# Language-model tower, one layer: the leaf products are stored to the DRAM scratch straight from VectorE's tile, one number at a time

## The chip, the cores and the metric

The kernel runs on one core of a Trainium2 chip. Its time is the device time of one execution in microseconds (us), here the median of three runs. The core has five engines with queues of their own: TensorE (PE; its weight loads are listed apart as PEld), VectorE (DVE), ScalarE (ACT), GpSimd (POOL) and SyncE (SP), which here only issues DMA transfers. Sixteen DMA engines move the data of all queues.

## The reference, cut to what matters

Token ids (16 sequences of 128) pick rows of an embedding table. Attention with a distance kernel is added, and then a feed-forward part in which each token weighs eight experts by the leaves of a binary tree of depth three:

```python
def _leaf_probs(flat_x, rw, rb):
    leaf = jnp.ones((n_tok, 1))
    for d in range(DEPTH):                       # DEPTH = 3, seven nodes
        off, n = (2 ** d - 1, 2 ** d)
        p = jax.nn.sigmoid(flat_x @ rw[off:off + n].T + rb[off:off + n])
        leaf = (leaf[:, :, None] * jnp.stack([1.0 - p, p], axis=2)).reshape(n_tok, 2 * n)
    return leaf                                  # eight numbers for each token
...
h = jnp.einsum('nd,edh->neh', flat_x, w1) + b1   # 8 experts, 128 -> 512
h = jax.nn.gelu(h, approximate=False)
y = jnp.einsum('neh,ehd->ned', h, w2) + b2       # 512 -> 128
out = jnp.einsum('ned,ne->nd', y, leaf_probs)    # the leaves weigh the experts
```

## The kernel before, in words

The 16 sequences are worked in four groups of four (`GB = 4`, so 512 tokens, `N = 512`). For a group the feed-forward part is 16 units (`U = 16`): each unit is half of one expert's hidden layer. PE makes the hidden values (`up`, three products for each of two tiles, since the operands are split into a high and a low part), ACT applies gelu with the bias (line 521), ACT or DVE rounds the result to its high part (lines 531, 709), DVE subtracts it to get the low part (line 711), and PE multiplies by the second weights into a bank of `y` (`down`, lines 987, 988 and 992). Two banks of `y` are used in turn by even and odd experts. After an expert's two units DVE mixes: `mix(g, e)` (line 721) adds a bias and multiplies by that expert's leaf, as a row spread over all partitions (`leaf_bc`), and POOL adds up the results.

Between the units of one group PE, ACT and DVE work on the attention of the next: `norm_turn`, `keys_queries`, `scores` and so on, each written into a fixed place of the loop over the unit number `s`. The order on each engine is written out by hand, and an engine takes its instructions strictly in that order. Two units are computed ahead: at step `s` PE does `up` of unit `s + 2` and then `down` of unit `s`.

The leaves of a group go this way. PE's router writes the seven logits, DVE adds the bias (`z`), ACT takes a tanh (line 505), and DVE's `leaves(n)` makes `side`, `leaf2` and `leaf3`. `leaf3` has the tokens on the 128 partitions, and 32 numbers on each: eight leaves for each of the four sequences. The mix needs them the other way round, as one row of 512 tokens for each leaf, on every partition. So PE turns `leaf3` (line 931) into a bank of PSUM, as 32 rows of 128; in group 0 DVE copies it to `leaf_t` (line 687, `first_leaves_turned`, between the work on unit 0 and that on unit 1), in the later groups ACT does (line 509, at step 1); SP stores `leaf_t` to a scratch in DRAM (line 352), waits until it has landed, and issues four reads (line 358) that spread two leaf rows each over the 128 partitions. In groups 1 to 3 each of the four also waits for the mixes of the group before, which are over by then. Behind them SP issues the output store of the group before.

`mix(g, 0)` waits for the first of these reads. `down(g, 4)` on PE, the first unit that writes that bank of `y` again, waits for `mix(g, 0)`:

```python
if kp == 0 and e != 1 and (g > 0 or e >= 2):
    pe.wait_ge(mixed, g * E + e - 1)
```

The other products of this stage, `leaf3` itself among them, stay in SBUF; the last expert of the last group reads its leaf from `leaf3` directly.

Of the kernel before, what the change touches and what calls it, by code (L numbers as in the profile page):

```python
# [6 lines left out]
def bass_lm_tower_kernel(  # L7
# [28 lines left out]
    P = 128  # L36
# [15 lines left out]
    LAM_MIN = 0.001  # L52
    GAP = 176
    ROWS = NODES + E + E * KT
# [8 lines left out]
    with ctx:  # L63
        def sb(name, shape, dt=f32):
            return ctx.enter_context(nc.sbuf_tensor(name, shape, dt))
# [44 lines left out]
        leaf3 = sb("leaf3", [P, 4, 2, GB])  # L110
        leaf_t = sb("leaf_t", [E * GB, S])

# [81 lines left out]
        leaf3_ready = sem("leaf3_ready")  # L194
        leaf_turned = sem("leaf_turned")
        leaf_t_ready = sem("leaf_t_ready")
        leaf_stored = sem("leaf_stored")
# [135 lines left out]
        def _(sp):  # L333
# [16 lines left out]
            def spread_leaves(n):  # L350
                sp.wait_ge(leaf_t_ready, n + 1)
                sp.dma_start(leaf_d[n, :, :].rearrange("e (b t) -> (e b) t", b=GB), leaf_t[:, :]).then_inc(leaf_stored, 16)
                sp.wait_ge(leaf_stored, 16 * n + 16)
                for j in range(E // 2):
                    if n > 0:
                        sp.wait_ge(mixed, (n - 1) * E + 2 * j + 2)
                    src = leaf_d[n:n + 1, 2 * j:2 * j + 2, :].rearrange("a e t -> a (e t)")
                    sp.dma_start(leaf_bc[:, 2 * j:2 * j + 2, :].rearrange("p e t -> p (e t)"),
                                 src.to_broadcast([P, 2 * N])).then_inc(leaf_spread[j], 16)
# [92 lines left out]
        def _(act):  # L452
# [53 lines left out]

            def leaves_turned(n):
                act.wait_ge(leaf_turned, n + 1)
                nc.scalar.activation(leaf_t[:, :], pa[0][0:E * GB, 0:S], ACT.Copy).then_inc(leaf_t_ready, 1)

            def gelu(g, u):
# [53 lines left out]
            for g in range(G):  # L565
                n = g + 1
                for s in range(U):
                    c = whole(n) if n < G else None
                    if c and s == 14:
                        expert_input(c)  # L570
                    ahead = (g, s + 2) if s + 2 < U else (n, s + 2 - U)
                    if ahead[0] < G:
                        gelu(*ahead)
                    if s == 1 and g > 0:
                        leaves_turned(g)
                    if ahead[0] < G:
                        high(*ahead)
                    if c:
                        if s == 2:
                            turned(c)  # L580
                        if s == 3:
                            keys(c)
                            query_squares(*c.pairs[0])
                            values(*c.pairs[0])
                        if s == 4:
                            query_squares(*c.pairs[1])
                            values(*c.pairs[1])
                        if s == 6:
                            softmax(c)
                        if s == 13:  # L590
                            input_high(c)
                        if s == 15:
                            router_tanh(n)
                    if g == 0 and s in later_tiles:
                        weights_high(later_tiles[s])
# [4 lines left out]
        def _(dve):  # L600
# [83 lines left out]

            def first_leaves_turned():
                dve.wait_ge(leaf_turned, 1)
                dve.tensor_copy(leaf_t[:, :], pa[0][0:E * GB, 0:S]).then_inc(leaf_t_ready, 1)

            def leaves(n):
# [5 lines left out]
                                  side[:, :, 1:3, :], ALU.mult).then_inc(leaf2_ready, 1)  # L695
                dve.wait_ge(leaf2_ready, n + 1)
                dve.tensor_tensor(leaf3[:, :, :, :].rearrange("p i j b -> p b i j"),
                                  leaf2[:, :, :, :].rearrange("p b i j -> p b (i j)").unsqueeze(3).to_broadcast([P, GB, 4, 2]),
# [98 lines left out]
            leaves(0)  # L797
            first_leaves_turned()
            split(0, 1)
# [66 lines left out]
        def _(pe):  # L866
# [7 lines left out]
            def norm_turn(k, c):  # L874
                pe.wait_ge(ln_done[k], c.turn)
                if k == 0 and c.group > 0:
                    pe.wait_ge(leaf_t_ready, c.group)
                bank, done = ((c.xn_bank, xn_turned), (c.x_bank, x_turned))[k]
# [44 lines left out]
            def router(n):  # L923
# [3 lines left out]
                last.then_inc(router_done, 1)  # L927

            def leaf_turn(n):
                pe.wait_ge(leaf3_ready, n + 1)  # L930
                turn(pa[0][0:E * GB, 0:P], leaf3[:, :, :, :].rearrange("p i j b -> p (i j b)"),
                     ident[:, :]).then_inc(leaf_turned, 1)

# [127 lines left out]
            for g in range(G):  # L1061
                n = g + 1
                for s in range(U):
# [5 lines left out]
                    elif c:  # L1069
                        up(n, s + 2 - U)  # L1070
                    if s == 1 and g > 0:
                        leaf_turn(g)
                    if c:
# [11 lines left out]
                    if s != U - 2 and not token_wise(g, s):  # L1085
                        down(g, s)
                    if s == 0 and g == 0:
                        leaf_turn(g)
                    if s == 1 and g > 0:
# [39 lines left out]
```

## Time and profile before

| | us |
|---|---|
| time, median of three runs (lowest, highest) | 227.49 (227.06, 227.96) |
| the profiled execution's own time | 227.49 |
| its span, first to last instruction | 225.7 |
| PE busy | 214.8 (95%) |
| PE weight loads busy | 176.7 (78%) |
| DVE busy | 176.6 (78%) |
| ACT busy | 166.7 (74%) |
| POOL busy | 91.5 (41%) |
| share of PE in the chain that ended last | 88% |
| `leaf_scratch` store, issue to landing (median of 4, 16 KB each) | 1.4 |
| `leaf_bc` spreads, issue to landing (median of 16, 512 KB each) | 5.4 |

The span is the profiled execution from its first to its last instruction; the remaining time lies around it. A busy share says how full an engine is over the whole span, not whether it sets the end. PE ran at a granted clock of 1.000 of full speed throughout.

### The profile page before, as it was taken

The page shows a single profiled execution, that of the slowest core. Times are in us where ns is not written, and L with a number is a line of the kernel's source. Part 1 is how long each engine was busy: PE and PEld are TensorE (multiplying, and loading weights), DVE is VectorE, ACT ScalarE, POOL GpSimd, SP SyncE. Part 2 cuts the span into 40 slices and gives each one's busy share as a digit, 9 for nine tenths or more (in the row PEclk, how much of TensorE's full clock was granted, in tenths as well). Part 3 has the DMA queues.
Part 4 walks back from the last instruction along what each step waited for, and adds up shares of the span by engine and source line. Part 5 has one row for each costly group of instructions (what it writes and reads, how often), then busy time and mean ns, then how long its engine had stood idle before and what let it go on. Part 6 is the DMA issues. An engine that isn't in the chain of part 4 may idle for free.

```text
span 225.7 us, 3081 instructions
## 1 busy us (share of the span) xinstructions
PE 214.8 (95%) x1045; PEld 176.7 (78%) x1045; DVE 176.6 (78%) x327; ACT 166.7 (74%) x253; POOL 91.5 (41%) x71
## 2 busy tenths in 40 slices
PE   0998899999999999999999999999999999999995
PEld 0976776888678887888888888888888888888885
DVE  3568689999796798775997798776997775999644
ACT  2078889989587777779687777779687787756840
POOL 4756709969688220203078420203073200222220
PEclk9999999999999999999999999999999999999999
DMA  2299318000001006600001006600000005700001
GB/s 43 62 305 374 100 54 322 0 3 0 0 0 35 15 0 189 232 4 1 0 1 35 15 0 190 232 3 0 0 1 0 3 0 182 241 0 3 0 0 47
DMA packets 11966, 15.18 MB, mean 67 GB/s; under 512 B 1888, under 2 KB 8623, under 8 KB 11951
## 3 DMA queue, kind: packets, MB, share of 16 engines
q1 hardware_dynamic: 10942, 13.80, 18.8%
q0 software_dynamic: 512, 1.05, 1.7%
q10 hardware_dynamic: 496, 0.15, 0.3%
q8 instruction: 8, 0.13, 0.3%
q14 instruction: 8, 0.06, 0.1%
HBM read 13.87 MB, written 1.11 MB: 66 GB/s over the span
## 4 chain that ended last, share of the span: by engine, by line
PE 88%; ACT 3%; DVE 3%; issue 1%; SPq 1%; POOL 1%; DMA 1%; ACTq 0%; POOLq 0%
PE hid L947 12%; PE hid L952 12%; PE hid L948 12%; PE y L987 12%; PE y L988 12%; PE y L992 12%; PE hid L1013 2%; PE pa L896 2%; PE hid L998 2%; PE y L982 2%; PE pa L905 1%; PE pa L887 1%; PE pa L926 1%; PE pa L920 1%; PE pa L880 1%
## 5 line engine op out<-in xcount | busy, mean ns | idle before, releaser
L521 ACT ACTIVATE g_full<-hid,small_t 128x512 f32<-128x512 f32 x120 | 80.3, 688 | 30.6 <-PE hid L952 27.1
L711 DVE TENSOR_TENSOR g_lo<-g_full,g_hi 128x1024 fp32r<-128x1024 f32 x60 | 81.9, 1366 | 15.0 <-ACT g_hi L531 14.2
L406 POOL TENSOR_TENSOR acc<-acc,part 128x512 f32<-128x512 f32 x23 | 33.9, 1475 | 88.3 <-DVE part L721 88.3
L947 PE MATMUL hid<-x_hi,w_hi 128*128 128x512 f32 (+1 forms) x132 | 53.0, 402 | 0.8 <-ACT x_hi L501 0.8
L952 PE MATMUL hid<-x_lo,w_hi 128*128 128x512 f32 (+1 forms) x132 | 50.5, 386 | 0.0
L948 PE MATMUL hid<-x_hi,w_lo 128*128 128x512 f32 (+1 forms) x132 | 50.5, 383 | 0.0
L987 PE MATMUL y<-g_hi,w_hi 128*128 128x512 f32 x120 | 48.5, 404 | 0.0
L988 PE MATMUL y<-g_hi,w_lo 128*128 128x512 f32 x120 | 46.9, 391 | 0.0
L531 ACT ACTIVATE g_hi<-g_full 128x1024 fp32r<-128x1024 f32 x39 | 41.3, 1060 | 1.1
L992 PE MATMUL y<-g_lo,w_hi 128*128 128x512 f32 x120 | 37.2, 391 | 0.0
L399 POOL TENSOR_TENSOR w_lo<-w_raw,w_hi 128x512 fp32r<-128x512 f32 x15 | 26.0, 1750 | 9.5 <-DVE xn L630 7.3
L947 PEld LDWEIGHTS hid<-x_hi,w_hi 128*128 128x128 f32 x132 | 24.8, 188 | 6.3 <-issue 1.0
L952 PEld LDWEIGHTS hid<-x_lo,w_hi 128*128 128x128 f32 x132 | 24.6, 188 | 5.3 <-DVE x_lo L676 0.2
L948 PEld LDWEIGHTS hid<-x_hi,w_lo 128*128 128x128 f32 x132 | 24.9, 188 | 4.9 <-issue 0.5
L992 PEld LDWEIGHTS y<-g_lo,w_hi 128*128 128x128 f32 x120 | 22.5, 188 | 5.2 <-DVE g_lo L711 0.4
L987 PEld LDWEIGHTS y<-g_hi,w_hi 128*128 128x128 f32 x120 | 22.6, 188 | 4.6
L988 PEld LDWEIGHTS y<-g_hi,w_lo 128*128 128x128 f32 x120 | 22.6, 188 | 4.1
L721 DVE SCALAR_TENSOR_TENSOR part<-y,small_t,leaf_bc 128x512 f32<-128x512 f32 x27 | 20.1, 745 | 4.8 <-PE y L992 4.8
L709 DVE CAST g_hi<-g_full 128x1024 fp32r<-128x1024 f32 x21 | 16.5, 787 | 2.7 <-ACT g_full L521 2.7
L383 POOL DMA_INDIRECT h<-in_L_tok_w_dram,ids_cols x12 | 14.6, 1217 | 2.8 <-issue 2.2
L390 POOL TENSOR_TENSOR rstd_ffn<-veps_ffn,neg_half 128x4 f32<-128x4 f32 (+1 forms) x5 | 7.2, 1438 | 16.0 <-DVE veps_ffn L624 16.0
L1013 PE MATMUL hid<-ident 128*128 128x128 f32 x40 | 7.8, 344 | 0.0
(121 smaller groups left out, 211.1 us busy)
## 6 DMA issues: line engine op xcount, KB each, us to landing
leaf_bc<-leaf_scratch SPq DMA_DIRECT2D x16, 512.0 KB, 5.4
w_raw<-in_L_ffn_w_dram SPq DMA_DIRECT2D x16, 256.0 KB, 5.9
out_dram<-h SPq DMA_DIRECT2D x3, 256.0 KB, 7.1
h<-in_L_tok_w_dram,ids_cols POOLq DMA_INDIRECT x12, 3.3
out_dram<-h SPq DMA_DIRECT2D x2, 64.0 KB, 1.6
out_dram<-h ACTq DMA_DIRECT2D x2, 64.0 KB, 1.6
wv_rows<-in_L_attn_Wv_dram SPq DMA_DIRECT2D x1, 64.0 KB
h<-in_L_tok_w_dram,ids_first POOLq DMA_INDIRECT x4, 2.5
```

Of the source, the lines that this page charges most:

```text
L399: nc.gpsimd.tensor_tensor(lo_tile(t), raw_tile(t), hi_tile(t).bitcast(f32), ALU.subtract).then_inc(w_lo_pool, 1)
L406: nc.gpsimd.tensor_tensor(acc[:, :], acc[:, :], part[:, e % 2, :], ALU.add).then_inc(added, 1)
L521: last = nc.scalar.activation(to[:, t * N:(t + 1) * N], hid[u % 2][:, t * N:(t + 1) * N], ACT.Gelu, bias=b1_t(e, kp * UT + t))
L531: nc.scalar.activation(g_hi[:, u % HS, :], g_full[:, u % 2, :], ACT.Copy).then_inc(g_hi_act, 1)
L711: dve.tensor_tensor(g_lo[:, u % HS, :], g_full[:, u % 2, :], g_hi[:, u % HS, :].bitcast(f32), ALU.subtract).then_inc(g_lo_done, 1)
L721: dve.scalar_tensor_tensor(out=dst, in0=y[e % 2][:, :], scalar=b2_t(e), in1=leaf_bc[:, e, :], op0=ALU.add, op1=ALU.mult).then_inc(mixed, 1)
L947: mm(dst, w_hi, x_hi[:, toks], start=True, stop=False)
L948: mm(dst, w_lo, x_hi[:, toks], start=False, stop=False)
L952: return mm(dst, w_hi, x_lo[:, toks], start=False, stop=True)
L987: mm(dst, w2_hi[:, e, k, :], g_hi[:, u % HS, t * N:(t + 1) * N], start=k == 0, stop=False)
L988: mm(dst, w2_lo[:, e, k, :], g_hi[:, u % HS, t * N:(t + 1) * N], start=False, stop=False)
L992: last = mm(dst, w2_hi[:, e, k, :], g_lo[:, u % HS, t * N:(t + 1) * N], start=False, stop=k == KT - 1)
```

## The change

`leaf_t` is gone, with the turn on PE and both copies into it. DVE's `leaf3` is stored directly: SP waits for `leaf3` and issues one transfer whose source is 128 partitions of 32 numbers, and whose destination is the scratch with the same layout as before. In DRAM neighbouring numbers of a partition now lie 128 floats apart, so the transfer carries the flag that allows slow, non-contiguous access. `leaves(n)` waits before it overwrites `leaf3` until the store of the group before has landed. `norm_turn`, which waited until the turned leaves had been copied out of the bank of PSUM that it writes, now waits for `z`, the last reader of that bank. The unused gap in SBUF grows by 128 floats, as much as `leaf_t` took.

```diff
-    GAP = 176
+    GAP = 304
...
-        leaf_t = sb("leaf_t", [E * GB, S])
...
             def spread_leaves(n):
-                sp.wait_ge(leaf_t_ready, n + 1)
-                sp.dma_start(leaf_d[n, :, :].rearrange("e (b t) -> (e b) t", b=GB), leaf_t[:, :]).then_inc(leaf_stored, 16)
+                sp.wait_ge(leaf3_ready, n + 1)
+                sp.dma_start(leaf_d[n, :, :].rearrange("e (b t) -> t (e b)", b=GB),
+                             leaf3[:, :, :, :].rearrange("t i j b -> t (i j b)"),
+                             allow_slow_non_contiguous=True).then_inc(leaf_stored, 16)
                 sp.wait_ge(leaf_stored, 16 * n + 16)
...
-            def leaves_turned(n):
-                act.wait_ge(leaf_turned, n + 1)
-                nc.scalar.activation(leaf_t[:, :], pa[0][0:E * GB, 0:S], ACT.Copy).then_inc(leaf_t_ready, 1)
...
-                    if s == 1 and g > 0:
-                        leaves_turned(g)
...
-            def first_leaves_turned():
-                dve.wait_ge(leaf_turned, 1)
-                dve.tensor_copy(leaf_t[:, :], pa[0][0:E * GB, 0:S]).then_inc(leaf_t_ready, 1)
...
                 dve.wait_ge(leaf2_ready, n + 1)
+                if n > 0:
+                    dve.wait_ge(leaf_stored, 16 * n)
...
             leaves(0)
-            first_leaves_turned()
             split(0, 1)
...
                 if k == 0 and c.group > 0:
-                    pe.wait_ge(leaf_t_ready, c.group)
+                    pe.wait_ge(z_ready, c.group)
...
-            def leaf_turn(n):
-                pe.wait_ge(leaf3_ready, n + 1)
-                turn(pa[0][0:E * GB, 0:P], leaf3[:, :, :, :].rearrange("p i j b -> p (i j b)"),
-                     ident[:, :]).then_inc(leaf_turned, 1)
...
-                    if s == 1 and g > 0:
-                        leaf_turn(g)
...
-                    if s == 0 and g == 0:
-                        leaf_turn(g)
```

## Rows read from the trace of the kernel before

**Rows 1.** Stretch, its us, busy us (instructions) of PE, PEld, DVE, ACT, POOL, clock, DMA

```profile
41.00:220.00 179.00, 179.00 (x845) 147.18 (x844) 145.31 (x235) 138.60 (x202) 65.87 (x44) 1.00 0.14 44
```

**Rows 2.** Chain that ended last, group 0: start us, us, what

```profile
30.04 0.12 PE pa L931
...
30.18 0.28 DVE leaf_t L687
30.46 0.61 DVE g_hi L709
...
31.09 1.24 DVE g_lo L711
...
32.41 1.28 ACT g_full L521 x2
...
38.07 1.13 PE pa L887 x2
```

**Rows 3.** The same chain, leaf turns of groups 1 and 3

```profile
83.36 0.11 PE pa L931
...
184.67 0.11 PE pa L931
```

**Rows 4.** Instructions in order, group 0: start, us, instruction [idle before, releaser]

```profile
27.71 2.60 ACT L521 ACTIVATE g_full<-hid,small_t 128x512 f32<-128x512 f32 x4
...
29.37 0.22 DVE L697 TENSOR_TENSOR leaf<-leaf,side 128x32 f32<-128x32 f32 x1
...
31.31 0.61 ACT L463 ACTIVATE w_hi<-w_raw 128x512 fp32r<-128x512 f32 x1
...
32.37 0.30 PEld L992 LDWEIGHTS y<-g_lo,w_hi 128*128 128x128 f32 x2 [0.38 <-DVE g_lo L711]
...
32.41 1.27 ACT L521 ACTIVATE g_full<-hid,small_t 128x512 f32<-128x512 f32 x2 [0.49 <-DVE g_lo L711]
...
38.07 0.30 PEld L887 LDWEIGHTS pa<-xn_t,wkqv_t 128*128 128x128 f32 x2 [0.82 <-ACT xn_t L467]
```

**Rows 5.** Instructions in order, group 1

```profile
82.47 0.22 DVE L697 TENSOR_TENSOR leaf<-leaf,side 128x32 f32<-128x32 f32 x1
...
84.25 0.32 SPq L352 DMA_DIRECT2D leaf_scratch<-leaf_t  x1
...
85.65 1.74 SPq L358 DMA_DIRECT2D leaf_bc<-leaf_scratch  x4
...
90.01 0.75 DVE L721 SCALAR_TENSOR_TENSOR acc<-y,small_t,leaf_bc 128x512 f32<-128x512 f32 x1 [0.27 <-DMA leaf_bc<-leaf_scratch]
...
94.00 0.39 PE L987 MATMUL y<-g_hi,w_hi 128*128 128x512 f32 x1
```

**Rows 6.** Instructions in order, start of `down(0, 4)`, then group 3

```profile
42.46 0.39 PE L987 MATMUL y<-g_hi,w_hi 128*128 128x512 f32 x1
...
182.38 0.22 DVE L697 TENSOR_TENSOR leaf<-leaf,side 128x32 f32<-128x32 f32 x1
...
187.65 1.74 SPq L358 DMA_DIRECT2D leaf_bc<-leaf_scratch  x4
...
191.56 0.75 DVE L721 SCALAR_TENSOR_TENSOR acc<-y,small_t,leaf_bc 128x512 f32<-128x512 f32 x1 [0.50 <-DMA leaf_bc<-leaf_scratch]
...
193.28 0.39 PE L987 MATMUL y<-g_hi,w_hi 128*128 128x512 f32 x1
```

**Rows 7.** Busy us by stretch, during the leaf store of group 1

```profile
85.00:85.25 0.25, 0.25 (x4) 0.25 (x3) 0.25 (x2) 0.17 (x1) 0.00 (x0) 1.00 0.25 64
```

**Rows 8.** DMA queues (packets, MB, engine share): 1.9 to 2.45, 5.3 to 6.5, 224.5 to 225

```profile
DMA packets 506, 0.01 MB, mean 25 GB/s; under 512 B 483, under 2 KB 506, under 8 KB 506
...
q1 hardware_dynamic: 464, 0.00, 43.7%
...
q1 hardware_dynamic: 143, 0.00, 5.6%
...
q10 hardware_dynamic: 144, 0.07, 43.1%
```

More of the change, by code:

```diff
@@ L194, in bass_lm_tower_kernel @@
         leaf3_ready = sem("leaf3_ready")
-        leaf_turned = sem("leaf_turned")
-        leaf_t_ready = sem("leaf_t_ready")
         leaf_stored = sem("leaf_stored")
```

## The prediction

> **What bounds the kernel now.** I read the busy table by stretches first. In the stretch from 41 to 220 us, TensorE (PE) is busy for all of its 179.00 us [rows 1]: nothing else can shorten that part, and only what takes time from PE or makes it wait can move it. Next the chain of waits, in two places. After the first leaves it leaves PE [rows 2]: the turn on PE (0.12), VectorE's (DVE) copy of `leaf_t` (0.28), the rounding and subtraction of unit 1 on DVE (0.61 and 1.24), ScalarE's (ACT) gelu of unit 3, and so on to the copy of `xn_t`, behind which PE starts again at 38.07. So the first copy lies on the path that sets the end. From there on the chain is PE alone; in the later groups a leaf turn shows as one link of 0.11 [rows 3]. Third, the instructions in order of time around each leaf stage [rows 4 to 6], and last what the DMA engines moved in short stretches [rows 7, 8].
>
> **What the change removes.** *Group 0.* `leaf3` is ready at 29.37 + 0.22 = 29.59. Unit 1's gelu is done by then: four gelus run from 27.71 for 2.60 us, and its two are the first two, so by about 29.0 [rows 4]. DVE now waits for PE's turn and copies; its next link starts at 30.46 [rows 2]. Without both, DVE goes on at about 29.6, 0.87 earlier, and the low part of unit 1 is ready near 31.5 instead of 32.33. How much of that arrives? ACT's gelu of unit 3 started at 32.41 after 0.49 of waiting for DVE, but before that wait ACT was rounding weights from 31.31 for 0.61, to 31.92 [rows 4]. It can come forward to 31.95, so by 0.46. From there ACT's links to `xn_t` follow closely in the chain, so PE's start at 38.07 comes 0.46 earlier. PE itself would be ready: it loses its own 0.38 of waiting for the low part and the 0.12 of the turn, and its weight load stood 0.82 ahead of `xn_t` [rows 4]. These two are not added, the path through ACT is the longer one. Group 0 gives 0.46.
>
> *Groups 1 to 3.* The turn takes 0.11 of PE on the chain in each (group 1's and group 3's rows stand, group 2's reads the same) [rows 3]: 3 x 0.11 = 0.33. ACT's copies in these groups (some 0.25 us each) lie beside a full PE, with ACT waiting for PE elsewhere; I put them at nothing. Were ACT the bound there they would be worth 0.75 more.
>
> Sum: 0.46 + 0.33 = 0.79.
>
> **What it adds.** The store now writes every number by itself: 128 x 32 = 4,096 numbers, 128 floats apart in DRAM along a partition's row, where it wrote 32 rows of 512 B. SP waits for the store's landing before it issues the four spreads, and `mix(g, 0)` on DVE waits for the first spread. Before, group 1's store was issued at 84.25, and the first spread at 85.65 [rows 5]; its 16 KB moved between 85.00 and 85.25 (64 GB/s for 0.25 us) [rows 7]. That is 1.40 from issue to landing, of which 0.75 lies ahead of the data and 0.40 behind it, 1.15 in all.
>
> How long is the landing T of the new store? No row shows numbers written one by one. The nearest row is the mirror image at the kernel's start: the first group's ids are read from DRAM number by number, 4 x 128 = 512 of them. In 0.55 us the engines took 506 packets, 483 of them under 512 B [rows 8]: 0.92 a ns over 16 engines, 17.4 ns each on one engine. At that pace 256 numbers on each engine take 4.45 us, and T = 1.15 + 4.45 = 5.6. Counting the SP queue's 464 packets alone gives 4.85 and T = 6.0. I take 5.8. From below: those 464 packets kept the engines busy for only 43.7% of 16 x 0.55 us, 8.3 ns each, so at best 256 x 8.3 = 2.1 and T = 3.3. From above: the router's bias, one short row of DRAM read for each of the 128 partitions, came at 143 packets in 1.2 us [rows 8], 0.12 a ns; 4,096 at that pace are 34.4 us, T = 35.5. I lean on the ids' row because its pattern of addresses is the store's own, read instead of written; the broadcast reads one and the same place.
>
> That each number is a transfer of its own is what the ids' packets show. The Trainium skill's page DMA: Bandwidth & Descriptors (Rules for kernel authors) says that a strided last dimension becomes one descriptor per element and advises against it; the ids' 483 small packets agree. If instead the source's contiguous rows counted (128 B a partition), T would be about 1.4 as before; the sum would still be 0.79, but with four microseconds more room.
>
> **The room.** What happens when T grows? `down(g, 4)` on PE may start only after `mix(g, 0)`, because both use the same bank of `y`. From `leaf3` to that point each group has a fixed remainder: 0.03 to SP, the first spread, 0.75 of mix, 0.05 to PE. Group 1: `leaf3` at 82.69, first spread from issue to mix 90.01 - 85.65 = 4.36, PE at 94.00 less the 0.11 that it gains [rows 5]: 93.89 - 82.69 - 5.19 = 6.0. Group 2 repeats this with 5.9. Group 3: 182.60, spread 191.56 - 187.65 = 3.91, PE at 193.28 - 0.11: 5.8 [rows 6]. Group 0: 29.59, the spread as short as group 3's, PE at 42.46 less 0.46 [rows 6]: 7.7. Beyond these, PE stands still for what is over, once per group: three microseconds for each microsecond of T, four beyond 7.7. With T = 5.8 none is crossed, and the sum stays 0.79. It is a near thing, and I say so: mix itself comes up to 2.9 us later than now in group 1 (leaf3 to spread was 2.96). DVE has waits to swallow that; the low part behind it is needed by PE only at the unit after.
>
> **Other edits.** `leaves(n)` now waits on DVE for the store of the group before; behind it queue the leaf product, the last mix and the last add. That store was issued some 50 us earlier, so the wait is free unless T reaches that. `norm_turn` waits for `z` instead of `leaf_t`; z is the earlier of the two, so nothing. The larger gap keeps later addresses where they were. On SP, the spreads and the output store of the group before move later with T; nobody waits for that output store before the end.
>
> **Forecast.** The profiled execution took 227.49 us for its span of 225.7; 227.49 is also the median of the three runs. 227.49 - 0.79 = 226.70.
>
> **Rivals.**
> 1. *A written number costs what a written row costs.* In the last stores, 128 rows of 512 B and their signals, 144 packets, took 43.1% of 16 x 0.5 us: 24 ns each [rows 8]. If a packet to DRAM costs that whatever its size, T = 1.15 + 256 x 0.024 = 7.3, and PE waits 1.3 + 1.4 + 1.5 = 4.2 in groups 1 to 3. Time 226.70 + 4.2 = 230.9, slower than before. For it: packets to DRAM are the same direction. Against it: those packets carried 128 times the bytes. It decides in the wait of `down(g, 4)` and turns the sign at T = 6.2, where three waits eat the 0.79.
> 2. *A number written is read and written.* If each takes the ids' 17.4 ns twice, 256 x 0.0348 = 8.9, T = 10.05: PE waits 2.3 + 4.05 + 4.15 + 4.25 = 14.7, time 241.4. For it, no row at all speaks; against it only that the ids show no such second packet, and they were reads. The Trainium skill's DMA: Bandwidth & Descriptors (Specifications) says that below 512 B a transfer is a read-modify-write; no run here shows it.
> 3. *The broadcast's pace*, T = 35.5: waits of 27.8 + 29.5 + 29.6 + 29.7 = 116.6, time 343. Against it: the ids went seven times faster.
> 4. *More gain.* All of DVE's 0.87 in group 0 arrives: 227.49 - 0.87 - 0.33 = 226.29. It needs ACT free at 31.55, and its row of weights speaks against it.
> 5. *Nothing gained*: the earlier start of GpSimd's weight work in group 0 slows DVE's subtractions beside it and takes back the 0.46 (227.2), or T lands between 5.9 and 6.4, with waits of 0.1 to 1.5 (up to 228.2).
>
> **How the numbers follow.** Forecast 0.40, rival 5 0.10, rival 1 with T up to 8.5 0.22, rival 2 0.14, slower still 0.05, rival 4 0.09. The likeliest one's own range is 226.3 to 227.2. The range of eight in ten must reach both signs: 226.2 to 242, which leaves out rival 3, half of what lies near rival 2 and the far end of rival 4. About 0.5% (1.1 us) is what a measurement can tell from no change: faster 0.09, same 0.48, slower 0.43 (rival 1, 2, 3 and a little of 5).
>
> **What would show it.** No turn of leaves on PE and no `leaf_t`; DVE's rounding of unit 1 at about 29.6 in group 0, PE behind `xn_t` at 37.6; from the store's issue to the first spread about 5.8 us; `mix(1, 0)` near 92.4, and no wait of PE before `down(g, 4)`. Waits of PE for DVE's mix of about T - 6 in each of groups 1 to 3 would make the forecast wrong.

## The result: 24% slower, with the profile after

The kernel after took 281.97 us (median of six, 278.38 to 284.05), the kernel before beside it 227.28 (226.98 to 227.96). The ratio is 1.236, 95% interval 1.233 to 1.239. The forecast was 226.7, its range 226.2 to 242. The ratio and its interval leave out the two longest of the six, 283.28 and 284.05, which are over 1.5% above the shortest; the profiled execution is the longest, and the sums below, unless told otherwise, are made with its numbers.

Waits of the kernel after: engine and line, what was waited for, us in total, times, longest.

```profile
DVE acc L712 <- DMA leaf_bc<-leaf_scratch: 57.6, 4, 16.0
PE y L972 <- DVE acc L712: 47.4, 4, 12.4
```

Four times, once in each group, DVE's `mix(g, 0)` waits for the first spread, and PE waits for that mix at the first product of `down(g, 4)` (line 972 is 987 of before). The page's list of DMA issues (KB each, median us to landing) names the cause:

```profile
leaf_bc<-leaf_scratch SPq DMA_DIRECT2D x16, 512.0 KB, 6.8
...
leaf_scratch<-leaf SPq DMA_DIRECT2D x4, 16.0 KB, 16.7
```

What the DMA engines did from 29 to 46 us, in group 0 (40 slices, busy tenths; then the packets):

```profile
DMA  0005777113003002281200010000000000000000
...
DMA packets 4113, 0.02 MB, mean 1 GB/s; under 512 B 4112, under 2 KB 4112, under 8 KB 4112
```

The store of 16 KB is issued at 29.42 and lands 16.4 us later, where the table of before has 1.4. Over the four groups it is 16.4 to 17.3. The line of digits shows something odd: each digit is 0.425 us, and the DMA engines are busy only near the start. Two thirds of the packets run between 30.4 and 32.0, a trickle goes on until about 38 us, then nothing; the store still lands only at 45.87. The chain of waits of the kernel after (start us, us, what) says the same:

```profile
29.42 16.44 DMA leaf_scratch<-leaf
...
45.87 5.39 DMA leaf_bc<-leaf_scratch
...
52.25 0.76 PE y L972
53.01 0.43 PE y L973
...
58.51 0.23 PE hid L937
```

In [rows 2] PE came back into the chain behind `xn_t`; here it comes back only behind the mix. And the last two lines carry a second loss: a product on PE takes 0.43 us behind the wait, and 0.23 again at 58.51. Granted clock and busy time by stretches, 10 us of each group from the end of its wait (columns as in [rows 1]):

```profile
52.25:62.25 10.00, 10.00 (x37) 8.40 (x38) 8.54 (x11) 4.11 (x7) 4.40 (x3) 0.70 0.18 74
118.85:128.85 10.00, 10.00 (x40) 8.53 (x41) 7.82 (x10) 4.40 (x7) 1.76 (x2) 0.78 0.28 102
184.09:194.09 10.00, 9.99 (x41) 8.55 (x42) 7.94 (x11) 4.58 (x8) 1.96 (x2) 0.80 0.26 98
246.97:256.97 10.00, 10.00 (x32) 8.01 (x33) 8.08 (x12) 3.81 (x5) 2.37 (x2) 0.70 0.26 97
```

PE is full in all four, but at a mean clock of 0.70 to 0.80: having stood still for 10.5 to 12.4 us, it runs for some 4 to 6 us after each wait at the lower of its two levels (half of full speed, 1.2 GHz), then at full speed. Lost: 3.0 + 2.2 + 2.0 + 3.0 = 10.2 us. In [rows 1] the clock was 1.00 over 179 us.

That closes the account: waits 47.4, clock 10.2, less a gain of about 0.9 (below) is 56.7; measured 284.05 - 227.49 = 56.6.

Group 1 in order of time, against [rows 5]:

```profile
95.05 0.22 DVE L688 TENSOR_TENSOR leaf<-leaf,side 128x32 f32<-128x32 f32 x1
...
95.29 0.37 SPq L349 DMA_DIRECT2D leaf_scratch<-leaf  x1
...
112.10 2.00 SPq L357 DMA_DIRECT2D leaf_bc<-leaf_scratch  x4
...
117.95 0.75 DVE L712 SCALAR_TENSOR_TENSOR acc<-y,small_t,leaf_bc 128x512 f32<-128x512 f32 x1 [15.74 <-DMA leaf_bc<-leaf_scratch]
118.85 0.77 PE L972 MATMUL y<-g_hi,w_hi 128*128 128x512 f32 x1 [12.23 <-DVE acc L712]
```

From the store's issue to the spreads' issue it is T = 16.8 us. The spread itself took 5.85 to the mix instead of 4.36, 1.5 more. The prediction's room was 6.0: 16.8 - 6.0 + 1.5 = 12.3, and PE waited 12.23. The same sum gives 10.3, 12.5 and 12.4 in groups 0, 2 and 3, against 10.46, 12.45 and 12.31. So the rule was right; what went into it, T, was not, and a spread behind such a store was slower than the rule had it.

### The profile page after: what moved, and what is told of

Its sections match the earlier page's. It is cut to its first block, busy times and chain, and to the rows that moved or that the text cites. A ratio compares the mean times of both kernels' runs of the same rounds, so it can differ in the third digit from the quotient of the medians.

```text
span 282.2 us, 3072 instructions
## 1 busy us (share of the span) xinstructions
PE 224.3 (79%) x1041; PEld 183.7 (65%) x1041; DVE 176.3 (62%) x326; ACT 166.7 (59%) x250; POOL 89.8 (32%) x71
## 4 chain that ended last, share of the span: by engine, by line
PE 51%; DMA 32%; DVE 8%; ACT 5%; issue 2%; SPq 1%; POOL 1%; DVEq 0%; POOLq 0%; ACTq 0%
DMA leaf_scratch<-leaf 24%; DMA leaf_bc<-leaf_scratch 8%; PE y L972 8%; PE y L973 7%; PE y L977 7%; PE hid L932 6%; PE hid L933 6%; PE hid L937 6%; DVE g_lo L702 3%; ACT g_full L516 2%; ACT g_hi L526 2%; PE hid L998 1%; PE pa L886 1%; PE hid L983 1%; PE y L967 1%
## 5 line engine op out<-in xcount | busy, mean ns | idle before, releaser
L972 PE MATMUL y<-g_hi,w_hi 128*128 128x512 f32 x120 | 50.9, 424 | 47.4 <-DVE acc L712 47.4
L972 PEld LDWEIGHTS y<-g_hi,w_hi 128*128 128x128 f32 x120 | 23.8, 198 | 53.5 <-issue 49.0
L932 PE MATMUL hid<-x_hi,w_hi 128*128 128x512 f32 (+1 forms) x132 | 54.3, 412 | 0.8 <-ACT x_hi L500 0.8
L937 PE MATMUL hid<-x_lo,w_hi 128*128 128x512 f32 (+1 forms) x132 | 51.2, 391 | 0.0
L973 PE MATMUL y<-g_hi,w_lo 128*128 128x512 f32 x120 | 48.9, 408 | 0.0
L712 DVE SCALAR_TENSOR_TENSOR acc<-y,small_t,leaf_bc 128x512 f32<-128x512 f32 x4 | 3.0, 750 | 57.6 <-DMA leaf_bc<-leaf_scratch 57.6
L977 PE MATMUL y<-g_lo,w_hi 128*128 128x512 f32 x120 | 38.8, 406 | 0.0
L476 ACT ACTIVATE q_sq<-pa,lam 128x128 f32<-128x128 f32 x6 | 2.2, 368 | 44.7 <-PE pa L886 44.7
L398 POOL TENSOR_TENSOR w_lo<-w_raw,w_hi 128x512 fp32r<-128x512 f32 x15 | 24.4, 1648 | 9.3 <-DVE xn L623 6.4
L973 PEld LDWEIGHTS y<-g_hi,w_lo 128*128 128x128 f32 x120 | 23.9, 199 | 4.4
L700 DVE CAST g_hi<-g_full 128x1024 fp32r<-128x1024 f32 x21 | 18.2, 869 | 1.8 <-ACT g_full L516 1.6
```

Source lines behind the costliest of these rows:

```text
L398: nc.gpsimd.tensor_tensor(lo_tile(t), raw_tile(t), hi_tile(t).bitcast(f32), ALU.subtract).then_inc(w_lo_pool, 1)
L712: dve.scalar_tensor_tensor(out=dst, in0=y[e % 2][:, :], scalar=b2_t(e), in1=leaf_bc[:, e, :], op0=ALU.add, op1=ALU.mult).then_inc(mixed, 1)
L932: mm(dst, w_hi, x_hi[:, toks], start=True, stop=False)
L937: return mm(dst, w_hi, x_lo[:, toks], start=False, stop=True)
L972: mm(dst, w2_hi[:, e, k, :], g_hi[:, u % HS, t * N:(t + 1) * N], start=k == 0, stop=False)
L973: mm(dst, w2_lo[:, e, k, :], g_hi[:, u % HS, t * N:(t + 1) * N], start=False, stop=False)
```

## The experiments

Nine kernels, to settle two things: whether the removals and the room rule hold, and why 4,096 small writes take 16 us.

**The removals alone.** The change as it is, but the store goes to the scratch row by row (128 rows of 128 B); the leaves then lie in the scratch unturned, so the turning is left out.

```diff
-                sp.dma_start(leaf_d[n, :, :].rearrange("e (b t) -> t (e b)", b=GB),
+                sp.dma_start(leaf_d[n, :, :].rearrange("e n -> (e n)").rearrange("(t c) -> t c", t=P),
```

> The changed kernel, but the store writes leaf3 as 128 whole rows of 128 B, one for each partition, instead of number by number; the scratch then holds the leaves in another order, so the mix takes wrong leaves: the turning of the leaves is left out. It is the change's removals (turn and copies) without the slow store. If the sum of the removals was right: 227.3 - 0.8 = 226.5, landing of the store about 1.5 us, PE behind xn_t near 37.6 instead of 38.07. Rival: the removals lie beside other work and the time is the kernel's before, 227.3.

226.33 us against 227.18, ratio 0.9955 (0.994 to 0.9971): 0.85 faster, the interval is 0.66 to 1.36. The store landed in 1.4 and PE had no wait for a mix. So the sum of 0.79 lies in the interval, and the loss comes from the way the store writes. Group 0 in this kernel's timeline, against [rows 4]:

```profile
29.67 0.22 DVE L687 TENSOR_TENSOR leaf<-leaf,side 128x32 f32<-128x32 f32 x1
...
37.77 0.30 PEld L876 LDWEIGHTS pa<-xn_t,wkqv_t 128*128 128x128 f32 x2 [0.59 <-ACT xn_t L465]
```

From `leaf3` to the weight load behind `xn_t` it is 8.10; before it was 38.07 - 29.37 = 8.70. Group 0 gave 0.60. From there to PE's last turn of `acc` (line 1006 of before, at 220.91; here at 220.05) it is 182.28 against 182.84, so groups 1 to 3 gave 0.56 in these two profiled executions, not 0.33: each place where the turn was gives 0.09 to 0.10, and one step of the attention, PE's first product with `prob_t` in group 0's loop, comes another 0.11 earlier. In return this execution reached `leaf3` 0.30 later (29.67 against 29.37); in the kernels here that moment lies anywhere from 29.0 to 29.7. So the match of 0.79 with 0.85 is in part luck.

**The store by itself, in ten forms.** From the kernel before, with single transfers behind its end, each issued once, when the one ahead had landed. All move 4,096 numbers out of SBUF unless told otherwise.

```diff
+                ("p_turned", [32, P], "c t -> t c", src, None),          # the change's layout; also 2,048, 1,024, 512 numbers
+                ("p_spaced", [32, P, 16], "c t x -> t c x", src, 0),      # the same, each number 64 B from the next
+                ("p_ownrows", [P, 32, 16], "t c x -> t c x", src, 0),     # the same, each partition in a part of its own
+                ("p_apart", [P, 32], None, apart, None),                  # a partition's 32 numbers side by side, as 32 pieces
+                ("p_runs", [P, 32], None, src, None),                     # the same bytes in 128 pieces of 128 B
```

> The kernel before, with ten transfers added behind its last output store, each issued alone by SP and waited for before the next. All but the last two store 4-byte numbers (or runs) of the identity tile to DRAM: p_turned has the change's own layout (128 x 32 numbers, 512 B apart along a partition's row, neighbouring partitions 4 B apart); p_turned16, p_turned8 and p_turned4 are the same with 16, 8 and 4 numbers a partition; p_spaced keeps the layout but puts 64 B between neighbouring numbers; p_ownrows gives each partition 2 KB of its own, 64 B between its numbers; p_apart reads every second number and writes each partition's 32 numbers side by side; p_runs stores the 128 runs of 128 B whole; then the turned numbers are read back into SBUF one by one, and at last 4,096 numbers go from SBUF to SBUF. Theory A, the memory takes each small write as work of its own (about 3.8 ns each, from the 16.7 us in the changed kernel): p_turned, p_spaced, p_ownrows and p_apart all land after 15 to 18 us, 16 numbers after about 9, 8 after 5, 4 after 3; reading back and SBUF to SBUF after 3.5 to 6. Rival B, neighbours collide (several engines write into the same 64 or 512 B): p_turned 16.7, but p_spaced and p_ownrows 3.5 to 6. Rival C, every 4-byte piece costs a DMA engine some 60 ns wherever it goes: all number-by-number transfers 15 to 18 us, reading back and SBUF to SBUF too. p_runs 1.4 to 2 us by all three.

DMA issues of this kernel (the first four are 4,096, 2,048, 1,024 and 512 numbers; the last two read the turned numbers back, and move 4,096 numbers within SBUF):

```profile
p_turned<-ident SPq DMA_DIRECT2D x1, 16.0 KB, 15.2
p_turned<-ident SPq DMA_DIRECT2D x1, 8.0 KB, 11.0
p_turned<-ident SPq DMA_DIRECT2D x1, 4.0 KB, 8.4
p_turned<-ident SPq DMA_DIRECT2D x1, 2.0 KB, 8.7
p_spaced<-ident SPq DMA_DIRECT2D x1, 16.0 KB, 8.2
p_ownrows<-ident SPq DMA_DIRECT2D x1, 16.0 KB, 8.6
p_apart<-ident SPq DMA_DIRECT2D x1, 16.0 KB, 28.0
p_runs<-ident SPq DMA_DIRECT2D x1, 16.0 KB, 2.3
gap_to_2k<-p_turned SPq DMA_DIRECT2D x1, 16.0 KB, 4.1
gap_to_2k<-ident SPq DMA_DIRECT2D x1, 16.0 KB, 4.1
```

The store is slow with nothing beside it (15.2). The same 4,096 pieces read take 4.1, between the prediction's 3.3 and its 5.8: the pace taken from the ids is a pace of reading. So C, a price of each piece wherever it goes, falls. A and B each fall short alone, since there are two costs, both of writing to DRAM: about 8 us even where each number has a place to itself, and more where numbers share a place (15.2; 28.0 where the numbers of one partition lie side by side). That 512 numbers land no sooner than 1,024 has to do with what follows the packets: the last packet of the 512 ends 1.3 us after the issue, that of the 1,024 1.6, and then nothing moves for 7.4 and 6.8 us. Why that stretch does not shrink with the count is not shown. The 128 rows of 128 B took 2.3 here, above the 1.4 to 2 that was expected, and 1.4 in the kernel of the removals alone.

**How far apart, and how long.** The same way, 4,096 pieces each: single numbers 4, 8, 16, 32, 64, 128 and 512 B apart, then whole pieces of 32 and 64 B, at last the first again with a 512 KB read from ACT's queue beside it.

```diff
+        PROBES = [("p_by4", 1, 1), ("p_by8", 2, 1), ("p_by16", 4, 1), ("p_by32", 8, 1), ("p_by64", 16, 1), ("p_by128", 32, 1),
+                  ("p_by512", 128, 1), ("w_32of64", 16, 8), ("w_64of128", 32, 16), ("w_64of64", 16, 16)]   # distance, length in numbers
```

> The kernel before with single transfers behind its last output store, as in the first probes, each waited for before the next: stores of 4,096 pieces in the change's order, from 128 partitions of 32. Seven store one number a piece, with neighbouring partitions' numbers 4, 8, 16, 32, 64, 128 and 512 B apart (p_by4 to p_by512). Three store longer pieces: 32 B every 64 (w_32of64), 64 B every 128 (w_64of128), 64 B side by side (w_64of64). Then p_last stores as p_by4 once more while ACT, some 2 us later, reads two leaf rows into all partitions from its own queue (512 KB). Measured: p_by4 15.2, 64 B apart 8.2, reading back 4.1. Theory A2, a write of part of a memory line is read, changed and written back, and writes to one line wait for each other: the landing falls with the distance up to the line's size and stays at 8 from there (64, 128, 512 alike; 32 tells whether the line is 32 or 64 B), and pieces that fill lines (w_64of128, w_64of64) land like the reading back, 3 to 5 us. Rival B2, no lines but a row or channel of the memory: the landing keeps falling beyond 64 B, to about 4 at 512, and whole pieces 64 of 128 are no better than a number at 128, 8. ACT's read beside p_last: lands after 4 to 6 us if only the SP queue is held up, after 12 or more if the memory or the engines are.

DMA issues of this kernel, one short stretch for each in that order (ACT's read stands ahead of the store that it ran beside):

```profile
p_by<-w_raw SPq DMA_DIRECT2D x1, 16.0 KB, 15.7
p_by<-w_raw SPq DMA_DIRECT2D x1, 16.0 KB, 14.9
p_by<-w_raw SPq DMA_DIRECT2D x1, 16.0 KB, 11.4
p_by<-w_raw SPq DMA_DIRECT2D x1, 16.0 KB, 9.3
p_by<-w_raw SPq DMA_DIRECT2D x1, 16.0 KB, 7.8
p_by<-w_raw SPq DMA_DIRECT2D x1, 16.0 KB, 8.4
p_by<-w_raw SPq DMA_DIRECT2D x1, 16.0 KB, 7.0
w_32of<-w_raw SPq DMA_DIRECT2D x1, 128.0 KB, 4.5
w_64of<-w_raw SPq DMA_DIRECT2D x1, 256.0 KB, 4.5
w_64of<-w_raw SPq DMA_DIRECT2D x1, 256.0 KB, 4.4
leaf_bc<-leaf_scratch ACTq DMA_DIRECT2D x1, 512.0 KB, 9.6
p_last<-w_raw SPq DMA_DIRECT2D x1, 16.0 KB, 16.9
```

The layout of the change was measured twice by itself, 15.2 and 15.7, and numbers 64 B apart 8.2 and 7.8: differences of half a microsecond between rows say nothing. Eight times the bytes in as many pieces land three times sooner. 4,096 whole pieces of 32 B cost about what reading the numbers costs (4.5 and 4.1); single numbers cost 7.0 to 8.6 where each has 64 B or more to itself, and more the closer the neighbours are. Two views of the DMA engines set it beside the 32 B pieces: first the single numbers (225.5 to 241.3 us, a digit is 0.395 us), then the pieces of 32 B (300 to 304.6, a digit is 0.115 us), 4,112 packets in both:

```profile
DMA  0038775250132265250000000000000000000000
...
q1 hardware_dynamic: 4112, 0.02, 17.6%
...
DMA  0000000006997777777777777777760000000000
...
q1 hardware_dynamic: 4112, 0.13, 40.8%
```

With whole pieces the engines work evenly until 1.1 us before the landing, and their last packet ends 3.4 us after the issue. With single numbers they send two thirds in the first 3 us, need 8.2 for the last, and the landing comes another 7.5 behind it. So of the 11.2 us more, 4.8 lie ahead of the last packet and 6.4 behind it, where no DMA engine sends anything.

That second part goes with how close the numbers lie, not with their count: 1.1 us for whole pieces, 3.2 to 3.6 where numbers have 64 B or more to themselves, 4.3 to 5.1 at 8 to 32 B, 6.8 to 7.5 side by side from several partitions for 512, 1,024 or 4,096 of them (8.7 for 2,048), 12.1 side by side from one. Since the same packets within SBUF land after 4.1, the cost lies in writing numbers to DRAM. This is A2's side. B2 does not fit: single numbers 512 B apart still take 7.0, where it had about 4, and 64 B of 128 land in 4.5, where it had some 8 as for a number at 128. How large a place is that is read and written back, A2's rows leave open: 32 B written whole pay nothing, yet numbers 32 B apart take 9.3, a little more than those with 64 B or more. No piece between 4 and 32 B was tried.

The Trainium skill says that below 512 B a transfer is a read-modify-write (DMA: Bandwidth & Descriptors, Specifications). For single numbers the rows show a cost that fits; for 32 B, well under that size, none shows, and here the rows decide.

ACT's read came in between its two expectations (4 to 6, or 12 and more): it lands after 9.6, where the first spread of a group takes 3.8 to 4.4 from SP's queue in the kernel before; no read from ACT's queue was run alone.

**Is it the number of pieces, in the kernel itself?** The removals alone, with 4,096 pieces of 32 B stored to another place, ahead of the row store and waited for as the change waits (the turning is left out).

```diff
+                sp.dma_start(side_d.rearrange("c t x -> t c x")[:, :, 0:8],
+                             w1_raw[:, 0, 0:256].rearrange("t (c x) -> t c x", x=8),
+                             allow_slow_non_contiguous=True).then_inc(leaf_stored, 16)
```

> The changed kernel, but in place of the 4,096 numbers each group's store writes 4,096 pieces of 32 B (weights, to a scratch of its own that nobody reads), and a second transfer fills the leaf scratch with leaf3's whole partition rows, in a wrong order: the turning of the leaves is left out. The spreads wait for both. As many pieces from as many partitions, eight times the bytes, but no piece smaller than 32 B. If it is the writing of less than 32 B that costs, the landing is 4.5 to 5 us, under the room of 5.8, and the time that of the removals alone, 226.3 to 227. Rival, the number of pieces costs: landing 12 us or more and 260 to 282.

226.28 us against 227.47, ratio 0.9941 (0.9924 to 0.9958). The spreads were issued 4.7 us after the store (29.85 to 34.52 in group 0), DVE waited 3.7 for spreads in all, and PE not once. So a T of 4.7, below the room of 5.8, costs nothing, as the room rule says, and as many pieces do no harm when each is 32 B.

**A quarter of the numbers.** 1,024 numbers stored one by one, the other six leaves' rows as whole rows (their turning is left out).

```diff
+                sp.dma_start(leaf_d[n, 0:2, :].rearrange("e (b t) -> t (e b)", b=GB),
+                             leaf3[:, 0:1, :, :].rearrange("t i j b -> t (i j b)"),
+                             allow_slow_non_contiguous=True).then_inc(leaf_stored, 16)
```

> The changed kernel, but only two leaves of eight are stored number by number (1,024 numbers a group); the other six rows are filled from whole partition rows by a second transfer, so they hold leaves in a wrong order: three quarters of the turning are left out. It tests the rule of the room at a shorter landing. By the probes 1,024 numbers land after 8.4 us, with the second issue 8.5 to 9. PE should then wait T - 6.0, T - 5.9, T - 5.8 and T - 7.7 in groups 1, 2, 3 and 0, some 9 us in all, and the time be 226.4 + 9 = 235 to 237, if waits of 1 to 3 us cost no clock; rival, each wait also loses about 2 us of clock as the long ones did: 242 to 245.

253.80 us, ratio 1.1131 (1.1082 to 1.1181), more than either theory said. The two stores landed in 9.2 and 9.7 (median), and the spreads went out 10.9 us after the first (group 1) where 8.5 to 9 were expected: a quarter of the numbers has over half of the landing (9.2 of 16.7) and half of the loss (26 of 55 us). Group 1 in its timeline:

```profile
87.65 0.37 SPq L349 DMA_DIRECT2D leaf_scratch<-leaf  x1
...
98.54 1.74 SPq L359 DMA_DIRECT2D leaf_bc<-leaf_scratch  x4
...
103.53 0.76 PE L974 MATMUL y<-g_hi,w_hi 128*128 128x512 f32 x1 [4.54 <-DVE acc L714]
```

PE waited 18.4 in all, four times; for group 1 the room rule gives 10.9 - 6.0, less 0.26 for a shorter spread, 4.6. The profiled execution took 253.94; less 18.4 and less the kernel of the removals alone (226.7, its profiled execution) 8.9 are left, which is the lower clock again: over the 10 us behind the four waits the granted clock was 0.72, 0.75, 0.75 and 0.86 on a full PE, 2.8 + 2.5 + 2.5 + 1.4 = 9.2 us, though these waits are only 3.2 to 5.8 us long. So of the two theories the rival, clock beside the wait, had the right terms, with too short a T.

**Is the clock a cost of its own?** The kernel after, with turns of the identity on PE ahead of each wait of `down(g, 4)`, into a bank that is free then.

```diff
+                if kp == 0 and e == 2:
+                    pe.wait_ge(gelu_done, i + 2)
+                    fill(70 if g == 0 else 95)
```

> The changed kernel with turns of the identity on PE (70 in group 0, 95 in each later one) in place of standing still ahead of unit 4's second product, into the idle half of a bank. In the changed kernel PE waited 47.4 us there, the clock fell, and the matmuls behind each wait went at half pace for some microseconds; 281.8 less (226.4 + 47.4) leaves 8 us. If these 8 are the clock: granted clock near 1.0 all through, the same lateness of the mix, and 273 to 275. Rival: they come from the late work of DVE and ACT behind the wait: 280 to 282 as before.

269.00 us, ratio 1.1826 (1.1782 to 1.187), clock 1.000: 12.7 less than the four runs of the kernel after that its ratio rests on (median 281.74). Not all of that is clock, since the store also landed sooner (15.6) and DVE waited 51.2 for spreads, 6.4 less; that is why the time lies below the 273 to 275. The rest, 6.3 by the medians and 8.4 by the profiled executions, is what the clock cost; the rows of the clock gave 10.2. Where the 2 between them go, and whether the store landed sooner because PE was busy, stays open. That a full PE keeps the clock, and that the clock was a cost of its own, is shown.

**Does the slow write hurt only who waits for it?** The kernel before, its turned path kept, with the change's store to another place as a second one: once ahead of the four spreads, once behind them. Only the next group's `leaves` and the end of SP's work wait for it. The diff shows the first.

```diff
                 sp.wait_ge(leaf_stored, 16 * n + 16)
+                sp.dma_start(side_d[n, :, :].rearrange("e (b t) -> t (e b)", b=GB),
+                             leaf3[:, :, :, :].rearrange("t i j b -> t (i j b)"),
+                             allow_slow_non_contiguous=True).then_inc(side_stored, 16)
...
```

> The kernel before with its turn, copy and store, and beside them the number-by-number store of leaf3 into a second scratch that nobody reads, issued between the old store's landing and the spreads; only the next group's leaf3 and the kernel's end wait for it. Theory W, the waiting alone costs: the spreads pass the slow store, mix(g, 0) comes as before, 227.3 to 228.5. Rival T, the traffic itself costs: the memory or the queue is held up by the pending writes, the spreads land some 12 to 16 us late, and the time is 270 to 282, as in the changed kernel.

> The kernel before with its turn, copy and store, and the number-by-number store into a second scratch that nobody reads, this time issued behind the four spreads instead of ahead of them. Ahead of them it cost 56 us. If that was because reads queue behind pending small writes, the spreads now land as before (4 to 6 us), only the output store behind it is late, which nobody waits for, and the time is 227.3 to 228.5. Rival: pending small writes hold up the memory for the spreads beside them too (ACT's own read beside such a store landed after 9.6 instead of some 4.3 us), mix(g, 0) is 3 to 6 us late, PE waits in groups 1 to 3, and the time is 232 to 245.

Ahead of them: 283.21 us, ratio 1.2451 (1.2416 to 1.2485). DMA issues of this kernel:

```profile
leaf_bc<-leaf_scratch SPq DMA_DIRECT2D x16, 512.0 KB, 18.9
...
side_scratch<-leaf SPq DMA_DIRECT2D x4, 16.0 KB, 16.2
```

The spreads waited for the row store alone, which landed in 1.4, and were issued right behind the small writes; yet they landed 18.9 us after issue instead of 5.4. So the theory that only SP's wait for the landing costs, falls: reads in the same queue behind these writes are held up about as long without it. The read from ACT's queue beside such writes took 9.6 (above), half of that. Behind the spreads: 227.26 us, ratio 0.9993 (0.9984 to 1.0003), the small writes landing in 18.2 and the spreads in 5.6. The output store in the same queue now lands after 18.3 instead of 7.1, and nobody waits for it. So the same slow transfer costs nothing where nothing that matters stands behind it.

**A turn without PE, and whole pieces.** DVE turns the 128 x 32 leaves in its blocks of 32 x 32, and SP stores four blocks of 32 rows of 128 B. This computes everything.

```diff
+                dve.transpose(leaf_q[:, :], leaf3[:, :, :, :].rearrange("p i j b -> p (i j b)")).then_inc(leaf_q_ready, 1)
...
+                for q in range(S // 32):
+                    sp.dma_start(by_leaf[:, 32 * q:32 * q + 32], leaf_q[32 * q:32 * q + 32, :]).then_inc(leaf_stored, 16)
```

> The changed kernel, but VectorE turns leaf3 in blocks of 32 x 32 into one more tile (one instruction a group), and SP stores it in four transfers of 32 rows of 128 B; nothing on PE, no copy from PSUM. DVE pays one more instruction, some 0.2 to 0.3 us, the store four issues, so the spreads start about 3 us after leaf3, as before. If only the store's landing was wrong with the change: 226.5 to 226.9, faster than both. Rival: group 0's gain goes to the new instruction on DVE, whose path was the end's: 227.0 to 227.3. If short runs to DRAM are slow as well (128 of 128 B a transfer), the landing is over 6 us and the time above 228.

226.76 us (12 runs) against 227.18, ratio 0.9978 (0.9969 to 0.9987): faster than both kernels, than the one before by 0.42 (0.30 to 0.70). Group 0 in its timeline:

```profile
29.27 0.22 DVE L689 TENSOR_TENSOR leaf<-leaf,side 128x32 f32<-128x32 f32 x1
...
29.53 0.21 DVE L695 STREAM_TRANSPOSE leaf_q<-leaf 128x32 f32<-128x32 f32 x1
29.77 1.72 SPq L354 DMA_DIRECT2D leaf_scratch<-leaf_q  x4
...
32.52 1.76 SPq L360 DMA_DIRECT2D leaf_bc<-leaf_scratch  x4
...
37.38 0.30 PEld L882 LDWEIGHTS pa<-xn_t,wkqv_t 128*128 128x128 f32 x2 [0.57 <-ACT xn_t L469]
```

The turn takes 0.21 of DVE; the spreads go out 2.75 after the first store, under the room. From `leaf3` to the weight load it is 8.11, as in the removals alone. The Trainium skill's VectorE: DVE Perf Modes (The three transpose paths) tells of DVE's 32 x 32 blocks, and says that a plain DMA copy which turns by its strides is 19 times slower than the DMA's own transpose when the stride at the destination is large. No run here has that transpose; the strided store took 12 times the row store (16.7 against 1.4). This kernel takes 0.43 more than the removals alone. Of that 0.24 can be seen: in groups 1 and 2 DVE, with one instruction more, makes `xn` later, and PE's turn of it (line 880 of before) starts 0.12 later in each, counted from its turn of `acc` ahead of it. The rest is not settled; by the two profiled executions the kernels are only 0.1 apart.

## Why the prediction failed, step by step

- **What bounds the kernel: right.** PE filled the span, and every microsecond that it waited arrived in the time.
- **Gain in groups 1 to 3, 0.33, and the sum 0.79: near, in part by luck.** The removals alone gave 0.85 (0.66 to 1.36). The three turns are gone and gave 0.28 where they stood; small shifts made it 0.56 in one profiled execution, which had started 0.30 late.
- **Gain in group 0, 0.46: too small.** It was 0.60. The path through ACT was the right one, but the weights' row was read as keeping ACT until its listed end, 0.61 after its start. ACT's next gelu began 0.52 after the start of that row, so listed times of neighbours on ACT overlap. In the timeline of the kernel after:

```profile
31.11 0.61 ACT L462 ACTIVATE w_hi<-w_raw 128x512 fp32r<-128x512 f32 x1
...
31.63 1.25 ACT L516 ACTIVATE g_full<-hid,small_t 128x512 f32<-128x512 f32 x2
```

- **The landing T, 5.8: the step that failed.** The ids' row showed 4-byte reads, and the text argued that the same addresses written would cost the same. They do not: 4.1 read back against 15.2 written, and 16.4 to 17.3 in the kernel. Two terms were too small. The sum had 4.45 for the numbers, behind 0.75; in group 0 two thirds of them did go in 1.6 us, but the last ended 7.9 to 9.5 us after the issue, by group. And behind the last it had the 0.40 of a row store, where 7.3 to 8.9 passed. The bounds, 3.3 and 35.5, held the landing; the range that was given out did not reach the time.
- **The room and the wait of `down(g, 4)`: right.** Too late by T - 6.0, PE waits by as much: 12.3 worked out for group 1 with the slower spread, 12.23 measured, and as near in the other groups. Two other points agree, in group 1: T = 4.7 without a wait, and 10.9 with 4.54.
- **What follows a wait: missing.** The chances and prices took PE's wait as the whole cost. Two terms were left out: the half clock after it (10.2 in all), and spreads that landed 1.1 to 1.6 later in the kernel after. The rivals with T well above 6 lacked them; behind waits of 3.2 to 5.8 us the clock cost 1.4 to 2.8 each, and shorter waits were not measured.
- **The rivals.** Rival 2, a number written is read and written, named the right direction, writing, and the right place, with 241.4 instead of 282. Its size was twice a read's pace, but the measured cost is largely a stretch behind the last packet and grows with how close the numbers lie; that it is a reading and writing back is likely and not shown. It was given 0.14, with the sentence that no row speaks for it; the sentence of the Trainium skill named beside it did, and a rival that the Trainium skill speaks for and no row bounds asked for a wider range. Rival 1 (24 ns a packet, T = 7.3) falls with the pieces of 32 B, which land in 4.5. Rival 3 had the sign and, with T = 35.5, twice the landing.
- **Other edits at nothing: right.** DVE's wait for the last group's store does not appear among its waits; `norm_turn` has no wait for `z` among PE's.

## What to carry to other kernels

Price a DMA that writes single numbers to DRAM by a write, never by a read of the same pattern, and look where a transfer lands, not where its packets end. When an engine that is the bound is made to wait, add what its clock loses afterwards to the wait itself. Turn a small tile on an engine that has a moment for it (0.21 us here) rather than by the strides of a store, and if a scattered store must be, issue it behind everything that others wait for.

## What the runs showed of the hardware

- 4,096 numbers written to DRAM, with nothing else under way, land in 7.0 to 8.6 us where they lie 64 B or more apart, 9.3 at 32 B, 15.2 to 15.7 side by side from different partitions, 28.0 side by side from one partition; the same count in whole pieces of 32 B lands in 4.5. Between the last packet and the landing 3.2 to 12.1 us pass with single numbers, 1.1 with whole pieces. Which unit of the memory this is, and what it does in that time, no run here shows.
- Reads in a queue behind such writes landed late (18.9 us against 5.4) without any wait for them in the program; one read from another queue, issued beside them, took 9.6.
- After each of eight waits of 3.2 to 12.4 us TensorE's granted clock was at half for 3 to 6 us, worth 1.4 to 3.0 us each; with PE kept busy through the wait it stayed at 1.000.
